# A gated Householder recurrence: the key table's second part written in two halves, and the Gram products waiting for it half by half

## The diff under test

The second part of KB is written by two VectorE instructions of half the size (chunks 0 and 1, then 2 and 3) instead of one. Each raises the semaphore `s_kb`, which now counts six a group instead of five. The Gram products wait before chunk 0 for the first half and before chunk 2 for the second half, instead of once for the whole. `make_a` waits for the same event as before, with the new count.

```diff
             def gram(G, par):
-                te.wait_ge(s_kb, (NCH + 1) * (G + 1))
                 te.wait_ge(s_u, NCH * (G + 1))
                 for n in range(NCH):
+                    if n % 2 == 0:
+                        te.wait_ge(s_kb, (NCH + 2) * G + NCH + 1 + n // 2)
                     for c in range(CT):
                         for b in range(B):
...
             def make_a(G, par):
                 dve.wait_ge(s_lam, CT * (G + 1))
-                dve.wait_ge(s_kb, (NCH + 1) * G + NCH)
+                dve.wait_ge(s_kb, (NCH + 2) * G + NCH)
...
             def make_kb(G, par):
+
                 dve.wait_ge(s_nb, NCH * (G + 1))
-                dve.tensor_tensor(KB[:, :, 1, :], X[par][:, :, :], S[:, :, 1:L1], ALU.mult).then_inc(s_kb, 1)
+                for half in range(2):
+                    own = slice(2 * CB * half, 2 * CB * (half + 1))
+                    dve.tensor_tensor(KB[:, own, 1, :], X[par][:, own, :], S[:, own, 1:L1], ALU.mult).then_inc(s_kb, 1)
```

## The program it belongs to

```python
xi, z = jnp.split(jnp.einsum('btd,ed->bte', x, Win), 2, axis=-1)
lam = jnp.exp(-C * softplus(omega) * sigmoid(einsum(xi, Wl) + bl))
v = einsum(xi, Wv) + bv
def step(h_prev, inp):
    x_t, v_t, lam_t = inp
    vh = jnp.sum(v_t * h_prev, axis=-1, keepdims=True)
    vv = jnp.sum(v_t * v_t, axis=-1, keepdims=True)
    Qh = h_prev - 2.0 * v_t * (vh / vv)
    h = lam_t * Qh + (1.0 - lam_t) * x_t
    return (h, h)
# h over all t by lax.scan; output (silu(z) * h) @ Wout.T
```

## The kernel as it stood

| what | us |
|---|---|
| median of three runs | 684.37 (683.63 to 684.96) |
| the profiled execution, its own time | 687.67 |
| its span in the trace | 685.9 |
| TensorE matmuls busy, whole span | 593.5 (87%) |
| VectorE busy, whole span | 569.6 (83%) |
| ScalarE busy, whole span | 348.2 (51%) |
| VectorE busy in 219 to 259 us, inside the recurrence | 36.02 of 40.00 |
| TensorE matmuls busy in the same stretch | 38.12 of 40.00 |

### One profiled run, no edit

One profiled execution on the slowest core, in us unless ns is written; L12 is line 12 of the kernel. 1 busy time (PEld: TensorE's weight loads), 2 busy tenths in 40 slices (PEclk: granted clock), 3 DMA queues, 4 the chain that ended last, 5 costly groups with the idle time before them and its releaser, 6 DMA issues. The chain is left out here.

```text
span 685.9 us, 24092 instructions
## 1 busy us (share of the span) xinstructions
PE 593.5 (87%) x10078; PEld 361.7 (53%) x10078; DVE 569.6 (83%) x1828; ACT 348.2 (51%) x786; POOL 11.3 (2%) x26
## 2 busy tenths in 40 slices
PE   9999999999999999999888799996677744758996
PEld 3434435444444444444366677776665423546885
DVE  4257798998989989899887879877899988888995
ACT  2375664647456464564701265562124141855897
POOL 0000000000000000000000040000001000000000
PEclk9999999999999999999989999997558555555999
DMA  9001010000101002000220120002000000000113
GB/s 296 22 1 33 2 32 3 5 26 0 31 0 31 0 0 67 0 31 0 84 73 2 64 53 2 4 2 82 4 5 0 2 2 3 4 3 2 62 62 124
DMA packets 22759, 20.91 MB, mean 30 GB/s; under 512 B 1114, under 2 KB 20885, under 8 KB 22677
## 3 DMA queue, kind: packets, MB, share of 16 engines
q1 hardware_dynamic: 22677, 19.77, 9.2%
HBM read 15.58 MB, written 4.19 MB: 29 GB/s over the span
## 5 line engine op out<-in xcount | busy, mean ns | idle before, releaser
L201 PE MATMUL bank<-x_all 128*128 (+1 forms) x512 | 251.1, 614 | 2.7 <-ACT X L479 1.2
L201 PEld LDWEIGHTS bank<-x_all 128*128 128x128 f32 x512 | 87.1, 189 | 75.3 <-issue 62.6
L1221 PE MATMUL b_bank<-wout,HG 128*128 128x256 f32 x176 | 45.0, 400 | 0.9 <-ACT x_all L462 0.9
L396 ACT ACTIVATE HG<-bank 128x512 f32 (+1 forms) x32 | 19.0, 594 | 48.5 <-PE bank L201 48.5
L580 DVE TENSOR_TENSOR_SCAN S<-keep,lam 128x528 f32<-128x528 f32 x32 | 39.9, 1255 | 2.0 <-DVE St L653 1.2
L1556 PE MATMUL c_bank<-tri,Zd 32*32 32x32 f32 x1472 | 29.8, 252 | 13.3 <-issue 11.5
L694 DVE TENSOR_TENSOR_SCAN H<-lam,E 128x528 f32<-128x528 f32 x32 | 40.2, 1257 | 1.1
L1603 PE MATMUL c_bank<-unit,Zd 32*32 32x32 bf16 x616 | 20.8, 193 | 23.3 <-DVE Zd L1836 19.8
L1556 PEld LDWEIGHTS c_bank<-tri,Zd 32*32 32x32 f32 x1472 | 28.2, 174 | 15.7 <-issue 15.7
L1796 DVE TENSOR_TENSOR_SCAN HG<-HG 128x65 f32<-128x65 f32 x92 | 32.5, 354 | 4.5 <-ACT HG L1710 1.1
L1221 PEld LDWEIGHTS b_bank<-wout,HG 128*128 128x128 f32 x176 | 32.6, 195 | 6.7 <-issue 1.1
(11 more groups left out here) (250 smaller groups left out, 1278.4 us busy)
## 6 DMA issues: line engine op xcount, KB each, us to landing
x_all<-in_x_t SPq DMA_DIRECT2D x16, 256.0 KB, 3.2
x_all<-in_x_tok SPq DMA_DIRECT2D x8, 512.0 KB, 4.3
out_y<-x_all SPq DMA_DIRECT2D x7, 512.0 KB, 2.9
HG<-in_wlv_t SPq DMA_DIRECT2D x2, 1024.0 KB, 9.3
x_all<-in_win_t SPq DMA_DIRECT2D x2, 512.0 KB, 6.9
ctxT<-in_ctx_t SPq DMA_DIRECT2D x1, 616.0 KB, 5.5
HG<-in_win SPq DMA_DIRECT2D x1, 512.0 KB, 5.8
wout<-in_wout_t SPq DMA_DIRECT2D x1, 512.0 KB, 8.7
```

The lines of the kernel that those rows point to most:

```text
L201: return te.matmul(PJ[c][:, :], lhs, xT[:, at(par), k].rearrange("p o b t -> p (o b) t"), start=(k == 0), stop=(k == KD - 1))
L396: act.activation(HG[:, c, :, bass.ds(G * GT, GT)], PJ[c][:, :].rearrange("p (b t) -> p b t", b=B), ACT.Silu).then_inc(ev["z"], 1)
L1221: last = te.matmul(PO[n % 2][:, 0:D], token_tile(HG[:, c], i), wout[:, c, :], start=(c == 0), stop=(c == CT - 1))
```

## Measured

About level: a run takes 0.26% more time than it did.

| | us |
|---|---|
| after, median of 16 runs | 686.07 (684.92 to 687.59) |
| before, median of 16 runs beside them | 684.38 (682.93 to 687.42) |
| ratio, with its 95% interval | 1.0026 (1.0015 to 1.0038) |
| the profiled execution after, its own time and its span | 684.92, 683.2 |
| VectorE busy, whole span | 569.8 (83%) |

The kernel became 0.26% slower, 1.7 us by the medians. So the two traces are compared stretch by stretch, not end to end.

What follows compares the result with a forecast made beforehand. The prediction took VectorE to set the pace where the change acts; nothing gained from TensorE's earlier start, plus 0.6 us for one more VectorE instruction in each of eight groups, gave 685.0 us, 683.9 to 686.2 us in 8 of 10 cases.

Steps and rivals of the forecast that it cites:

- within 0.2%: Whole kernel: the outcome that its time stays within 0.2% of before, given a chance of 0.71.
- the first step: Gram in the recurrence: the mask starts once VectorE is free, 2.20 us after the product with lam, not when TensorE is done.
- The rival: Mask hangs on the Gram's end: each of eight groups gains 0.3 us less 0.06 us, about 682.5 us; faster by over 0.2%: 0.11.
- the second step: TensorE in the Gram: first half starts some 0.8 us earlier, but TensorE waits for St anyway, so nothing reaches the end.
- the third step: VectorE, second part of KB: two halves cost 0.06 to 0.14 us more than one, on the path, in eight groups.
- The sum: Whole kernel: no gain from the earlier Gram, 0.5 to 1.1 us added by the split, taken as 0.6 us: 685.0 us.

## Looking back

### Why the prediction was right, and what its sum missed

The prediction was 685.0 us, 0.6 us slower, with a range up to 686.2 us; measured were 686.07 against 684.38 us. The side and the range held; the size was off by a factor of nearly three, and "within 0.2%", which was given 0.71, was not the outcome. That the time still fell into the range is in part luck: more than half of the loss comes from a cause that the prediction does not have.

The main cause of the 1.7 us has two parts. The smaller lies in the recurrence, 0.52 us: the added VectorE instruction, 0.07 us in each of eight groups (2.21 us from the table's second part to the product with lam became 2.28 us), of which the first is taken up in a wait, and 0.08 us left of one scan that starts 0.37 us late there for a reason that is not shown. The larger that the traces show is not in the recurrence at all. The change makes VectorE's program four instructions longer, which moves its fetch boundaries (the places, 128 instructions apart, behind which the trace shows an instruction packet), and three of them come to lie on scans of the alignment (at 492, 535 and 594 us; the last group's table is made before 355 us), which then start 0.31, 0.35 and 0.29 us late, 0.95 us. The sum, 1.47 us, lies inside the measured interval (1.0 to 2.6 us); the remaining 0.2 us is below what these comparisons resolve.

- **The mask does not hang on the Gram** (the first step): right. VectorE came to the mask 2.20 us after the product with lam before and after, and with the two halves made but the Gram held back until both were there the kernel lost just as much (686.98 against 684.86 us). The rival, that each group gains 0.3 us since the mask does hang on the Gram, has no support in any trace. In the first group the mask does wait for the Gram, before and after; the prediction had counted that wait.
- **TensorE's earlier start is lost in its wait for St** (the second step): right in what came of it. The Gram started 0.6 us earlier (0.8 was foreseen as the most), and TensorE then stood 0.62 us before St. That it waited there before as well was read wrongly, from the idle time of a weight load: the matmuls of the six projections ran until St was there. Before:

```profile
229.09 2.84 PE L201 MATMUL bank<-x_all 128*128 x6
...
231.90 0.18 PE L233 MATMUL bank<-idle 128*32 128x1 bf16 x1
```

- **The price of one more instruction** (the third step), 0.06 to 0.14 us on the path: right, 0.07 us measured, since half of the fixed 0.14 us lies under the instruction ahead. The Trainium skill (Vector Engine (DVE) Microarchitecture Reference, section Measured stream behaviour on trn2) gives about 75 ns per instruction after the overlap in the queue; the trace agrees with 68 ns.
- **The sum** is the step that failed: it took the added instruction's time on the path for the whole cost, 0.6 us, and put at nothing, without a reason, what a longer program does to code that the change doesn't touch: 0.95 us by the traces. With the kernel before made four VectorE instructions longer by tiny writes in an idle stretch, and nothing else, the same three scans were late, and it took 686.63 against 684.95 us; made three longer, three other scans were late, each the instruction right behind a boundary of the change, and it took 686.58 against 684.58 us. With the change made one instruction longer still, all three scans were on time, and it took 685.37 against 684.95 us.

That the late scans go with fetching is shown by the pattern and by the packets. The late scans of the alignment in all these kernels lie a multiple of 128 instructions apart, they move by exactly as many instructions as the program grows, and the trace of DMA has an instruction packet of 8,192 bytes 0.65 to 0.70 us after the start of each late scan of the change, in every kernel that has them. At the other boundaries of the alignment, which the same count puts on semaphore waits, shuffles and element-wise operations, such packets follow too, 0.5 to 1 us after, but no step that lasts is seen. The Trainium skill (Runtime: NRT & Kernel Launch, section Instruction fetch mechanics) says that programs are fetched in blocks of 256 instructions and that crossing into the next is mostly hidden. The trace agrees with "mostly", and not with the size: 384 instructions between two of the late scans fit no 256, and the packets are of 8,192 bytes, one behind every 128 instructions.

The times fall the same way. By the medians, each of the six kernels with three late scans is 1.3 to 2.1 us slower than the kernel before beside it, and the three without lie between 0.6 us faster and 0.4 us slower; one of these three has the split table.

Not shown is why a boundary costs 0.3 us on these scans and nothing on their neighbours. The scan, 0.35 us long, is over before the packet starts, so it did not wait for those bytes; what it waited for, the trace does not name. Nor do the times alone give the size of the two parts: that rests on the traces.

### What to carry to other kernels

Splitting an instruction so that another engine may start earlier gains nothing where the splitting engine goes on to other work before it needs that engine's result; it costs one instruction's fixed share, here 0.07 us. Where a change of a few tenths of a per cent is to be explained, lay the untouched stages of both traces side by side, instruction by instruction: a change in the length of an engine's program cost 1 us here in code that it doesn't touch, and one instruction more put it right again. A control that only lengthens the program, with its instructions counted in the trace and not in the source, tells such a loss from the change's own.

### What the runs showed of the hardware that was not expected

- A step of 0.28 to 0.35 us at a fetch boundary of VectorE, in a run of short dependent instructions: six different scans of the alignment in all, three in each of the five kernels whose VectorE program is four instructions longer, and three others in the one where it is three longer.
- Not only scans are late, and not only in lengthened programs. In the kernel before, an element-wise operation of the first group, VectorE's 64th instruction with the waits counted, starts 0.51 us after the copy ahead of it:

```profile
53.00 0.18 DVE L612 COPY H<-X 128x16 f32<-128x16 f32 x1 [1.32 <-ACT X L479]
53.51 1.29 DVE L615 SCALAR_TENSOR_TENSOR X<-lam,X 128x512 f32<-128x512 f32 x2 [0.34 <-DVE H L612]
```

It is so in all seven kernels in which it is the 64th, with an instruction packet 0.65 to 0.68 us after its start. In the three whose writes at VectorE's start make it the 65th, 67th or 68th (the change with two writes, the kernel before with four and with five) it starts 0.22 us after the copy. Nothing is gained by that, because the mask of that group then waits 0.3 us longer for TensorE. With five writes:

```profile
DVE gm L631 <- PE bank L227: 1.6, 1, 1.6
```

- TensorE's granted clock fell from 2.4 to 1.2 GHz in the last group of the recurrence in some executions, after 338 us at the full clock with TensorE busy 95% of the time, and not in others: in the profiled execution after it stayed full up to 469 us. In the one before it fell twice there, for 3.4 us each (stretches of the trace: us, busy time of TensorE, its weight loads, VectorE, ScalarE and GpSimd, granted clock, DMA):

```profile
345.00:348.40 3.40, 3.40 (x10) 2.65 (x9) 3.33 (x5) 0.00 (x0) 0.00 (x0) 0.50 0.42 140
348.40:355.30 6.90, 4.77 (x171) 4.05 (x170) 6.76 (x13) 0.30 (x1) 0.00 (x0) 0.99 0.01 2
355.30:358.70 3.40, 3.40 (x10) 2.76 (x10) 2.35 (x9) 0.00 (x0) 0.00 (x0) 0.51 0.02 5
```

and VectorE waited 3.06 us for a level of the inverse. In the kernel whose Gram waits twice for a table made by one instruction, the clock was full at this place and the wait 0.80 us. Up to there the two traces keep the same distance, within 0.02 us, through all eight groups:

```profile
360.92 0.29 DVE L660 TENSOR_TENSOR gm<-bank,tri 128x128 f32<-128x128 f32 x1 [3.06 <-PE bank L251]
```

```profile
358.02 0.29 DVE L661 TENSOR_TENSOR gm<-bank,tri 128x128 f32<-128x128 f32 x1 [0.80 <-PE bank L252]
```

So 2.3 us of the span of one execution, more than the whole effect of the change, go with where a stretch of half clock falls.
